# Routing stage of an expert layer: tile sums before the counts, four transposes to a bank, four wide rank products, two buffers of normalised rows

## The diff under test

Six things are changed in `route`. The load of the gate is issued second, ahead of the load of the last three batches of x, and has a semaphore of its own; TensorE waits for it only ahead of the first logits. The normalised rows alternate between two buffers, and the loops over batches are written out. `chosen` is summed by one reduce for four tiles in place of one for each tile, and two new reduces sum it over all 16 tiles into `summed`; the counts are three products from `summed` in place of 64. Transposes of `chosen` and of `place` go four to a PSUM bank, each bank copied out in one activation into a buffer that holds all 16 tiles; those of `chosen` are issued before `to` is waited for. The products with `to` and `toT` follow four at a time. The ranks are four products of 512 columns in place of 32 of 64 columns.

```diff
--- before.py
+++ after.py
@@ -1818,6 +1818,7 @@
         x = st.sb("x", [P, NT, H])
         xT = st.sb("xT", [P, HC, T])
         ln = Columns(st, ps, ident, eps, None)
+        xn = [ln.xn, st.sb("xn1", [P, TT, H])]
         gateT = st.sb("gateT", [P, HC, NE])
         sim = st.sb("sim", [NE, NE])
         count = st.sb("count", [P, SLOT_TILES])
@@ -1843,7 +1844,8 @@
         indexf = st.sb("indexf", [P, NT, TOP])
         hot = st.sb("hot", [P, NT, TOP, NE])
         chosen = st.sb("chosen", [P, 2, NT, NE])
-        turned_sb = st.sb("turned_sb", [NE, 2, P])
+        turned_sb = st.sb("turned_sb", [NE, NT, P])
+        summed = st.sb("summed", [P, 2, NE])
         primary = st.sb("primary", [NE, NE])
         cand = st.sb("cand", [NE, NE])
         cbest = st.sb("cbest", [NE, TOP])
@@ -1863,7 +1865,9 @@
         expertf = st.sb("expertf", [1, SLOT_TILES])
         fours = st.sb("fours", [1, SLOT_TILES])
         zero = st.sb("zero", [P, H])
-        const_in, x_in_s, xn_out = st.sem("const_in"), st.sem("x_in"), st.sem("xn_out")
+        const_in, x_in_s = st.sem("const_in"), st.sem("x_in")
+        gate_in, xn_out = st.sem("gate_in"), [st.sem("xn_out0"), st.sem("xn_out1")]
+        summed_ready = st.sem("summed_ready")
         x_rest_in = st.sem("x_rest_in")
         logits, logits_moved = st.sem("logits"), st.sem("logits_moved")
         shifted, exps = st.sem("shifted"), st.sem("exps")
@@ -1888,8 +1892,8 @@
         def _(sp):
             tiles_of_x = x_in.rearrange("(n p) h -> p n h", p=P)
             sp.dma_start(x[:, 0:TT, :], tiles_of_x[:, 0:TT]).then_inc(x_in_s, 16)
+            sp.dma_start(gateT[:, :, :], dram["gateT"].rearrange("(c p) e -> p c e", p=P)).then_inc(gate_in, 16)
             sp.dma_start(x[:, TT:, :], tiles_of_x[:, TT:]).then_inc(x_rest_in, 16)
-            sp.dma_start(gateT[:, :, :], dram["gateT"].rearrange("(c p) e -> p c e", p=P)).then_inc(const_in, 16)
             sp.dma_start(sim[:, :], dram["similarity"]).then_inc(const_in, 16)
             sp.dma_start(count[:, :], dram["count_row"].to_broadcast([P, SLOT_TILES])).then_inc(const_in, 16)
             sp.dma_start(before[:, :], dram["before"]).then_inc(const_in, 16)
@@ -1901,16 +1905,17 @@
             sp.dma_start(xn_rows[B * T:B * T + P], zero[:, :]).then_inc(x_stored, 16)
             for k in range(ACCS):
                 sp.dma_start(out_rows[k][B * T:B * T + P], zero[:, :]).then_inc(x_stored, 16)
-            with sp.Fori(0, B) as b:
+            for b in range(B):
                 sp.wait_ge(ln.xn_ready, 1 + b + 1)
-                sp.dma_start(rows_of(xn_rows[0:B * T], b), ln.xn[:, :, :]).then_inc(xn_out, 16)
+                sp.dma_start(rows_of(xn_rows[0:B * T], b), xn[b % 2][:, :, :]).then_inc(xn_out[b % 2], 16)
             sp.wait_ge(x_in_s, 17)
             sp.wait_ge(x_rest_in, 17)
             sp.dma_start(out_rows[0][0:B * T].rearrange("(n p) h -> p n h", p=P), x[:, :, :]).then_inc(x_stored, 16)
             for k in range(1, ACCS):
                 sp.dma_start(out_rows[k][0:B * T].rearrange("(n p) h -> p n h", p=P),
                              zero[:, :].rearrange("p (o h) -> p o h", o=1).to_broadcast([P, NT, H])).then_inc(x_stored, 16)
-            sp.wait_ge(xn_out, 1 + 16 * B)
+            for k in range(2):
+                sp.wait_ge(xn_out[k], 1 + 16 * (B // 2))
             sp.wait_ge(x_stored, 1 + 16 * (2 * ACCS + 1))
 
         @block.gpsimd
@@ -1936,60 +1941,78 @@
                            ps[:, 2:4, :].rearrange("p a n -> p (a n)"), ACT.Copy).then_inc(logits_moved, 1)
             act.wait_ge(shifted, 2)
             act.activation(prob[:, :, :], prob[:, :, :], ACT.Exp).then_inc(exps, 1)
+
+            def take_turned(k):
+                g = k % (NT // 4)
+                act.wait_ge(later_turned, 1 + k + 1)
+                act.activation(turned_sb[:, 4 * g:4 * g + 4, :],
+                               ps[0:NE, k % 2, :].rearrange("p (a s) -> p a s", a=4), ACT.Copy).then_inc(later_moved, 1)
+
+            for k in range(NT // 4):
+                take_turned(k)
             act.wait_ge(to_turned, 2)
             act.activation(toT[:, :], ps[0:NE, 0, 0:NE], ACT.Copy).then_inc(to_moved, 1)
-            for k in range(2 * NT):
-                act.wait_ge(later_turned, 1 + k + 1)
-                if k >= 2:
-                    act.wait_ge(sent, 1 + k - 1)
-                act.activation(turned_sb[:, k % 2, :], ps[0:NE, k % 2, 0:P], ACT.Copy).then_inc(later_moved, 1)
+            for k in range(NT // 4):
+                take_turned(NT // 4 + k)
 
         @block.tensor
         def _(pe):
-            pe.wait_ge(const_in, 1 + 16 * 7)
             every_logit = ps[:, 2:4, :].rearrange("p a n -> p (a n)")
-            with pe.Fori(0, B) as b:
-                ln.tensor(pe, b)
+            for b in range(B):
+                pe.wait_ge(ln.xn_ready, 1 + b + 1)
+                for c in range(HC):
+                    pe.wait_ge(ln.xT_ready, 1 + HC * b + max(c - 1, 0))
+                    for i in range(TT):
+                        last = pe.transpose(ps[:, c % 2, i * P:(i + 1) * P], xn[b % 2][:, i, c * P:(c + 1) * P], ident)
+                    last.then_inc(ln.turned, 1)
                 pe.wait_ge(ln.xT_ready, 1 + HC * b + HC)
+                pe.wait_ge(gate_in, 17)
                 for i in range(TT):
                     for c in range(HC):
-                        last = pe.matmul(every_logit[:, bass.ds(TT * NE * b + i * NE, NE)],
+                        last = pe.matmul(every_logit[:, (TT * b + i) * NE:(TT * b + i + 1) * NE],
                                          xT[:, c, i * P:(i + 1) * P], gateT[:, c, :],
                                          start=(c == 0), stop=(c == HC - 1))
                 last.then_inc(logits, 1)
             pe.wait_ge(chosen_ready, 1 + B)
 
+            pe.wait_ge(summed_ready, 2)
+            pe.matmul(ps[:, 4, 0:2 * NE], ones, summed[:, :, :].rearrange("p s e -> p (s e)"), start=True, stop=True)
             for s in range(2):
-                for n in range(NT):
-                    pe.matmul(ps[:, 4, s * NE:(s + 1) * NE], ones, chosen[:, s, n, :],
-                              start=(n == 0), stop=(n == NT - 1))
-            for s in range(2):
-                for n in range(NT):
-                    last = pe.matmul(ps[0:NE, 5, s:s + 1], chosen[:, s, n, :], ones[:, 0:1],
-                                     start=(n == 0), stop=(n == NT - 1))
+                last = pe.matmul(ps[0:NE, 5, s:s + 1], summed[:, s, :], ones[:, 0:1], start=True, stop=True)
             last.then_inc(counts, 1)
+
+            def turn(k, rows):
+                g = k % (NT // 4)
+                pe.wait_ge(later_moved, 1 + max(k - 1, 0))
+                for a in range(4):
+                    last = pe.transpose(ps[0:NE, k % 2, a * P:(a + 1) * P], rows[:, 4 * g + a, :], ident)
+                last.then_inc(later_turned, 1)
+
+            def send(k, right):
+                g = k % (NT // 4)
+                pe.wait_ge(later_moved, 1 + k + 1)
+                for n in range(4 * g, 4 * g + 4):
+                    last = pe.matmul(ps[:, 6 + n // 8, n % 8 * NE:(n % 8 + 1) * NE], turned_sb[:, n, :], right,
+                                     start=True, stop=True)
+                if g == NT // 4 - 1:
+                    last.then_inc(sent, 1)
+
+            for k in range(NT // 4):
+                turn(k, chosen[:, 1, :, :])
             pe.wait_ge(to_ready, 2)
+            pe.wait_ge(later_moved, 1 + NT // 4)
             pe.transpose(ps[0:NE, 0, 0:NE], to[:, :], ident[0:NE, 0:NE]).then_inc(to_turned, 1)
-            pe.wait_ge(to_moved, 2)
-
-            def times(k, rows, right):
-
-                n = k % NT
-                if k >= 2:
-                    pe.wait_ge(later_moved, 1 + k - 1)
-                pe.transpose(ps[0:NE, k % 2, 0:P], rows, ident).then_inc(later_turned, 1)
-                pe.wait_ge(later_moved, 1 + k + 1)
-                pe.matmul(ps[:, 6 + n // 8, n % 8 * NE:(n % 8 + 1) * NE], turned_sb[:, k % 2, :], right,
-                          start=True, stop=True).then_inc(sent, 1)
-
-            for n in range(NT):
-                times(n, chosen[:, 1, n, :], to[:, :])
-
+            for k in range(NT // 4):
+                send(k, to[:, :])
+
+            pe.wait_ge(const_in, 1 + 16 * 6)
             pe.wait_ge(member_ready, 2)
-            for n in range(NT):
-                out = ps[:, 2 + n // 8, n % 8 * NE:(n % 8 + 1) * NE]
-                pe.matmul(out, before[:, :], member[:, n, :], start=True, stop=False)
-                pe.matmul(out, ones, earlier[:, n, :], start=False, stop=True)
+            for a in range(2):
+                some = slice(8 * a, 8 * a + 8)
+                pe.matmul(ps[:, 2 + a, :], before[:, :], member[:, some, :].rearrange("p n e -> p (n e)"),
+                          start=True, stop=False)
+                pe.matmul(ps[:, 2 + a, :], ones, earlier[:, some, :].rearrange("p n e -> p (n e)"),
```

(38 more changed lines are left out.)

## The program it belongs to

```python
x = x + _L1_ffn_ref(_layernorm(x, axis=-1), gate_weight, gate_up_proj, down_proj, similarity)

logits = x @ gate_weight.T
probs = softmax(logits)
top_val, top_idx = lax.top_k(probs, TOP_K)                  # TOP_K = 8 of E = 64
top_val = top_val / clip(top_val.sum(-1, keepdims=True), 1e-12)
sim = similarity.at[diag, diag].set(1.0)
primary_mask = zeros(E).at[top_idx[:, :SEL_K]].set(True)    # SEL_K = 4
secondary_mask = zeros(E).at[top_idx[:, SEL_K:]].set(True)
cand = where(primary_mask[None, :], sim, -inf)
best_primary, best_sim = argmax(cand, -1), max(cand, -1)
replace = secondary_mask & ~primary_mask & (best_sim >= 0.5)
mapping = where(replace, best_primary, arange(E))
rerouted = mapping[top_idx]
rerouted = rerouted.at[:, :SEL_K].set(top_idx[:, :SEL_K])
order = argsort(rerouted.reshape(-1))
xs = x[order // TOP_K]                                      # rows sorted by expert
gate, up = split(ragged_dot(xs, gate_up_proj.T, group_sizes), 2)
y = ragged_dot(silu(gate) * up, down_proj.T, group_sizes)
out = zeros_like(x).at[tok].add(y * w[:, None])
```

## Where the time went without the edit

| what | before |
|---|---|
| time, median of 3 runs | 5511.71 us (5510.17 to 5511.78) |
| profiled execution: its own time / its span | 5512.31 us / 5510.5 us |
| mean granted TensorE clock over the span | 0.900 |
| first load of the stage `route` issued | 4172.89 us |
| normalised rows of the first batch complete (start and length of L124) | 4184.11 us |
| granted TensorE clock, 4189 to 4235 us | 0.54 |
| granted TensorE clock, 4273 to 4316, 4316 to 4345, 4345 to 4372 us | 0.50 each |
| granted TensorE clock, 4400 to 4500 us (the loop of L2008) | 0.91 |
| TensorE busy in the loop of L2008, 256 matmul instructions | 85.7 us, 499 ns each |
| copy of a full bank by ScalarE, 128x512 (L1933) | 597 ns |

### One profiled run, no edit

The page is one execution under the profiler, slowest core; times in us unless marked ns, Lnnn a source line. Parts: engine busy times, 40 slices in busy tenths (PEclk is TensorE's granted clock), DMA queues, the critical chain, the costliest instruction groups (busy, mean ns, idle before and its releaser), DMA issues. The chain is left out here.

```text
span 5510.5 us, 52457 instructions
## 1 busy us (share of the span) xinstructions
PE 4357.4 (79%) x14017; PEld 2225.6 (40%) x14032; DVE 2880.8 (52%) x4215; ACT 1864.4 (34%) x3158; POOL 1538.6 (28%) x1188
## 2 busy tenths in 40 slices
PE   5647434567778676769999999999995589999996
PEld 2323212222223232234544554554553455555553
DVE  6773388568495775945535534544544362222222
ACT  2322256343342433324524533533541002222221
POOL 0000000068292874910000000000000076665663
PEclk8879767789899898989999999999996599999998
DMA  1003301210101001030010001000003028888876
GB/s 47 30 8 124 147 8 38 86 62 16 69 0 45 40 15 69 0 121 23 1 39 23 1 27 36 1 24 31 1 1 138 0 77 198 199 202 202 195 140 158
DMA packets 163481, 363.76 MB, mean 66 GB/s; under 512 B 12016, under 2 KB 47472, under 8 KB 156016
## 3 DMA queue, kind: packets, MB, share of 16 engines
q1 hardware_dynamic: 120304, 261.05, 13.9%
q0 software_dynamic: 43008, 100.69, 9.4%
HBM read 272.57 MB, written 89.13 MB: 66 GB/s over the span
## 5 line engine op out<-in xcount | busy, mean ns | idle before, releaser
L1279 PE MATMUL ps<-mb_ring,ident 128*128 128x512 f32 x1024 | 538.2, 674 | 323.1 <-POOL mb_ring L1168 283.5
L1923 POOL TENSOR_SCALAR rt_at_row<-rt_count,rt_slot_row 128x128 f32<-128x128 f32 x128 | 83.2, 667 | 2038.5 <-DVE rt_entry L2162 2036.8
L1159 POOL TENSOR_TENSOR mb_ring<-mb_u,mb_bcs 128x2048 f32<-128x2048 f32 x128 | 577.8, 4517 | 31.1 <-PE ps L1279 30.4
L2417 PE MATMUL ps<-sp_w_gu,sp_xgT 128*128 x1536 | 530.2, 488 | 2.4 <-ACT sp_xgT L2368 2.3
L1279 PEld LDWEIGHTS ps<-mb_ring,ident 128*128 128x128 f32 x1024 | 207.2, 212 | 652.1 <-POOL mb_ring L1168 306.5
L1219 ACT ACTIVATE ps<-mb_dt,mb_neg_a 128x511 f32<-128x511 f32 x512 | 329.5, 681 | 325.9 <-DVE ps L1316 233.8
L1647 PE MATMUL ps<-ca_pT,ca_v 128*128 128x512 f32 (+3 forms) x1024 | 410.9, 525 | 0.6 <-ACT ca_pT L1544 0.5
L1533 ACT ACTIVATE ca_prob<-ps,ca_ntop,ca_q_scale 128x640 f32<-128x640 f32 (+3 forms) x256 | 267.4, 1044 | 419.5 <-DVE ca_ntop L1734 337.9
L1316 DVE TENSOR_TENSOR_SCAN ps<-ps,mb_ring 128x1024 f32<-128x1024 f32 x160 | 367.4, 2296 | 56.3 <-ACT ps L1219 50.6
L2435 PE MATMUL ps<-sp_w_d,sp_hidT 96*128 x768 | 361.2, 593 | 0.0
L2346 POOL DMA_INDIRECT out_rows<-sp_y,sp_out_idx x192 | 308.1, 1605 | 176.1 <-POOL sp_out_idx L2340 164.6
(11 more groups left out here) (392 smaller groups left out, 7386.7 us busy)
## 6 DMA issues: line engine op xcount, KB each, us to landing
sp_w_gu<-in_guT SPq DMA_DIRECT2D x64, 768.0 KB, 6.8
mb_bcs<-bc_rows SPq DMA_DIRECT2D x32, 1024.0 KB, 11.3
sp_w_d<-in_downT SPq DMA_DIRECT2D x64, 384.0 KB, 8.8
mb_ring<-residual SPq DMA_DIRECT2D x8, 1024.0 KB, 5.7
sp_parts<-out_rows SPq DMA_DIRECT2D x8, 1024.0 KB, 7.4
tm_x_rows<-in_x SPq DMA_DIRECT2D x4, 1024.0 KB, 5.1
residual<-tm_x SPq DMA_DIRECT2D x4, 1024.0 KB, 4.4
ma_ln_xn<-residual SPq DMA_DIRECT2D x4, 1024.0 KB, 6.5
```

What stands on the lines that cost most here:

```text
L1159: pool.tensor_tensor(ring[:, s:s + 2, :, :].rearrange("p s n t -> p (s n) t"), u[:, d % 2, :].rearrange("p (a t) -> p a t", a=1).to_broadc ...
L1279: last = pe.matmul(ps[:, d % 2, :], ident, slot(k)[:, i, :], start=(j == 0 and i == 0), stop=(j == PU - 1 and i == 1))
L2417: last = pe.matmul(ps[:, 2 + s % 2, 0:2 * FI], xgT[:, s % 2, c, :], w_gu[:, w * HC + c, :], start=(c == 0), stop=(c == HC - 1))
```

## Forecast, written ahead of the run

The routing stage was taken as one serial chain, VectorE idle until TensorE finishes each step for all 16 tiles. Gains of 4 + 17 + 14 + 7 + 11 = 53 us gave 5458 us, range 5449 to 5470.

## Timing with the edit

The edit saved 1.1% of the run time.

| what | before | changed |
|---|---|---|
| time, median | 5510.94 us (5509.85 to 5511.78, 4 runs) | 5447.17 us (5441.0 to 5460.82, 4 runs) |
| profiled execution: its own time / its span | 5512.31 / 5510.5 us | 5449.53 / 5447.7 us |

The ratio is 0.9888, with a 95% interval from 0.9869 to 0.9907. The kernel is 63.8 us faster by the medians and 61.7 by the ratio, with an interval from 51 to 72; the forecast was 53.

What follows compares the result with a forecast made beforehand.

Steps and rivals of the forecast that it cites:

- counts: Routing stage, softmax to counts: three products remove 18.5 us of VectorE's 20.1 us wait; with reduces and new sums, net 17.
- ranks: Routing stage, members and ranks: eight 512-column instructions at 0.85 us make 6.8 against 14.3 us idle; gain 7 us.
- front: Start of the routing stage: TensorE starts up to 5.3 us earlier, the second buffer gives little; gain 4 us.
- map: Routing stage, `to` and products with it: 26.8 us falls to 12.5 as transposes run beside VectorE's chain; gain 14 us.
- places: Routing stage, after the ranks: grouped transposes, products and a first copy make about 11 of 22.4 us; gain 11 us.
- The way to a slower kernel that the forecast named: Slot-writing loop, 85.7 us busy: at half clock throughout it takes some 75 us more, about 5534 us; no chance given.

## Review

### Why the prediction was right, and which term was mis-sized

**The cause of the gain.** The routing stage is a serial chain in which VectorE waits for TensorE to finish all 16 tiles, and the change makes TensorE's part of each link short. VectorE's four long waits fell from 20.1, 23.0, 14.3 and 20.8 us to 0.7, 5.3, 6.3 and 8.9. With the counts, transposes and rank products alone changed, the kernel took 5459.17 us against 5514.81 (ratio 0.9899); with the front alone changed (gate loaded second, two buffers, loops written out), 5501.92 us (ratio 0.9983). The two add up: 55.7 + 9.4 = 65 us, and the whole change, timed beside them, gave 66. The direction and the mechanism of counts, map, ranks and places were forecast; that of the front failed in its second buffer. The size was forecast at 53 us and came to 63.8, so that the median of 5447.17 us lies 2 us below the forecast's range of 5449 to 5470.

**Counts: right.** The forecast took 18.5 us off the wait, gave 1.7 for wider reduces and 3 back for the new sums, 17 in all; its own rate for the sums, 1.5 to 2 us each, gave 3 to 4. With the counts alone changed, the step from the softmax to their first use fell from 60.2 to 43.0 us, and the kernel by 15.4 us (8.8 to 22.6). In the parts, the wait fell by 19.5, the reduces saved 1.4 and the sums cost 3.64.

**Map, ranks, places: right in what they remove, a little small.** Forecast at a granted clock of 0.50, they were 14, 7 and 11 us; in a trace with the old front and all the rest changed, where map and places ran at 0.50 and the ranks at 0.62, they gained 15.4, 7.9 and 11.5. The map was forecast to take 12.5 us, though its own terms, 5 and 6.9, make 11.9, and it took 11.4: its products began 4.3 us into the step and took 7.0. In the changed kernel the map ran at 0.69 and the places at 0.58, which added 2.3 and 0.8. The clock of the rank products was a small miss: it was held at 0.50, while it rose within the wide products (0.50 over the first half, 0.75 over the second). With the narrow products put back, TensorE was busy for 14.1 of 14.1 us, its clock stayed at 0.50, and the step took the 20.5 us of before.

**Front, from the stage's first load to the softmax: the term that was mis-sized, 4 us forecast and about 11 found.** The forecast said that TensorE was busy almost without a gap, so the second buffer would give little beside the earlier start. The earlier start was right: from the stage's first load to TensorE's first transpose 16.5 us fell to 11.3. The rest was wrong because it took one trace's clock for the kernel's. TensorE was the limit only because its logits ran at half clock (7.09 us a batch). In other executions the full clock comes early, a batch's logits take 3.79 us, and then the single buffer is the limit: VectorE waits 4.5 to 9.3 us for the store of the batch before it may go on. With the gate loaded second but one buffer kept, TensorE idled 6.41 us ahead of the second batch, and the kernel took 5512.12 us, no measurable gain (ratio 0.9995, 0.9985 to 1.0005); with the second buffer as well it took 5501.92. In the traces the front took 56.6 us with the early start and one buffer (clock 0.69), no less than the 55.2 of the old front at 0.70, and 45.7 us with two buffers (0.77). So the early start gains nothing without the second buffer; what the second buffer gains with the late start was not measured.

The front by kernel, from the first load to the softmax: with the old front 60.9, 55.2 and 61.0 us, mean 59.1; with the new one 45.9, 45.7, 47.9 and 53.0, mean 48.1. The difference is 11 us, of which the pair of first profiles, 60.9 and 45.9, showed 15. That pair overstates the change, as the clock differed by chance as well: the old front took 55.2 us where its clock came to 0.70.

**Did the change raise the clock?** In the ranks it did: in all three traces with the wide products the clock rose within them (0.62 to 0.63 over the stretch), and in all five with the narrow ones it stayed at 0.50. In the front no part of the change could be shown to raise it. The clock rose in some batches of the front in all eight traces, old fronts too (0.54, 0.70 and 0.54, against 0.77, 0.77, 0.75 and 0.63 for the new ones, and 0.69 with the early start alone). A busy engine at half clock is also what the old front shows: TensorE was busy with logits and transposes for 40.1 of 43.3 us, and only one batch's logits ran faster. The Trainium skill, in "TensorE: Matmul & The Clock Gate", section "Why this matters for your kernels", advises keeping TensorE continuously busy to have its full clock. The wide rank products agree with it (0.50, then 0.75); the narrow ones do not (0.50 to their end, busy throughout). Why the new fronts ran at a higher clock on the whole, and why the map ran at 0.69 in two traces of the changed kernel and at 0.50 in the two variants of it that have the same map (one with the old front, one with narrow ranks), stays open.

**The way to a slower kernel that the forecast named did not occur.** A half clock through the slot-writing loop would have cost some 75 us by its estimate; the loop's products were busy for 85.4 us against 85.7 before, at a granted clock of 0.97 in both.

**What is not the change's.** Code ahead of the stage is the same, yet the stage began between 4172.9 and 4179.4 us in the eight traces. The two profiled spans therefore differ by 62.8 us where the stage gained 70.8: 6.5 of the 8 us are the later start, 1.4 the rest after the stage.

### What to carry to other kernels

In a serial chain across engines such as this one, what VectorE waits less for TensorE comes back nearly whole (57 us less waiting, 55 us off the four steps); sum before the product, put transposes four to a bank, and give a shared stationary operand the widest moving operand, and check each step between the same two instructions in both traces. Before writing off a second buffer because an engine looks busy, ask whether it is busy only because of its clock: the limit was TensorE at a granted clock of 0.54 and the single buffer's store at 0.69. A difference of two profiles holds the clock's chance as well; here it was 4 us of the front's 15, and a third trace with the same code in that place showed it.

### What the runs showed of the hardware

- A narrow product costs what its weights cost. 66 matmul instructions of the ranks, 64 of them with 64 columns, took 14.1 us at a clock of 0.50, 0.21 us each, with the weight load busy for 13.97 of it; 512 columns took 0.89 us at a clock that was mostly 0.50 (four such instructions, from 4283.60 to 4287.14 us in the changed kernel, 3.54 us) and 0.43 at the full clock (128 of them in 55.20 us at a granted clock of 1.00). So eight times the columns cost some four times the time. The counts of the kernel before, both at 0.50, fit this, though there the moving columns fall together with those of the weights: with 128 columns of weights and 64 moving ones 0.22 us each (first row), with 64 columns of weights and one moving column 0.11 (second).

```profile
4273.03 13.92 PE L1964 MATMUL ps<-rt_chosen,ones 128*128 128x64 f32 x64 [40.31 <-DVE rt_chosen L2067]
4286.88 6.99 PE L1968 MATMUL ps<-ones,rt_chosen 128*64 128x1 f32 x64
```

The Trainium skill, "TensorE: Matmul & The Clock Gate", section "LDWEIGHTS (loading the stationary operand)", says that a weight load's time goes by its columns and not by its rows; by its formula an estimate for 128 columns is 107 ns. The traces agree in that half the columns take half the time. At the full clock 32 instructions of the logits, with 128 columns of weights, took 3.79 us, 0.12 each and near that estimate; at half clock it was 0.21 to 0.22, and the measurement decides.
- A reduce along a strided axis is dearer than one along neighbouring elements: 1,024 elements to 256 sums with a stride of 64 elements took 1.84 us (3.67 for two) where 1,024 contiguous elements, to 16 results, took 1.22. The new sums, 1,024 elements to 64 sums with the same stride, took 1.82, so the number of results hardly matters; but no run changed the stride alone. It was no matter of instruction overhead, as four times fewer instructions saved only 9% (4.03 to 3.67 us a batch).
